# TensorE's program written out instead of looped over the images, in a four-stage convolution block

## What was changed

On TensorE alone, the hardware loop becomes a Python loop, so that five bodies stand one after the other in its program, with m a number in each. SyncE, ScalarE, VectorE and GpSimd keep their loops. The matmuls, their order and the semaphores' values stay the same.

```diff
@@ -863,7 +863,7 @@
             pe.wait_ge(zeroed, N_ZERO)
             pe.wait_ge(w_in, 16)
             body(-1)
-            with pe.Fori(0, B - 3) as m:
+            for m in range(B - 3):
                 body(m)
             body(B - 3)
             body(B - 2)
```

## The computation

```python
x = x + _L0_conv_ref(_gn(x), w_qkv, w_proj, b_proj, rel_pos_h, rel_pos_w)  # attention in 4x4 windows
x = x + _L1_conv_ref(_gn(x), weight)                                       # one 3x3 convolution
x = x + _L2_conv_ref(_gn(x), W, b)                                         # 16 cells, below
x = x + _L3_conv_ref(_gn(x), weight_int8, scale_weight, bias)              # 3x3 convolution, quantised input

def _cell(w, bias, ins):                  # third stage: a 4x4 grid of these
    x = jnp.concatenate(ins, axis=1)      # up to 3 x 16 channels
    y = relu(conv3x3(x, w) + bias)        # 48 channels out: right, up, down
    return jnp.split(y, 3, axis=1)
```

## Baseline

| what | value |
|---|---|
| time, median of 3 runs | 3408.66 us (3399.5 to 3409.45) |
| profiled execution: time, span | 3410.37 us, 3408.5 us |
| TensorE (PE) busy, instructions | 2939.4 us (86%), 39580 matmuls |
| VectorE (DVE) busy | 2238.6 us (66%) |
| ScalarE (ACT) busy | 2071.0 us (61%) |
| mean granted TensorE clock | 0.943 |
| DMA queue q8, kind "instruction" | 320 packets, 5.24 MB |

### One profiled run, no edit

How to read it: one execution, slowest core, us unless ns; L and a number is a source line. 1 busy time by engine, 2 the same in 40 slices (tenths; PEclk the granted TensorE clock), 3 DMA queues, 4 the chain that set the end, 5 groups by cost and what they waited for, 6 DMA issues and landing times.

```text
span 3408.5 us, 87866 instructions
## 1 busy us (share of the span) xinstructions
PE 2939.4 (86%) x39580; PEld 1258.6 (37%) x39580; DVE 2238.6 (66%) x1962; ACT 2071.0 (61%) x2353; POOL 70.3 (2%) x163
## 2 busy tenths in 40 slices
PE   5775698988989899889988898989998999999943
PEld 5773233333333333333333333333333333333311
DVE  6565994779856994969676995789587961230013
ACT  1010976576757666666757675767667675767623
POOL 0001000000000000000000000000000000000000
PEclk9887898999989999999999999999999999999977
DMA  3011656576646756666737755575666664775566
GB/s 58 0 10 19 86 73 82 68 96 94 80 68 83 104 68 82 78 87 96 94 51 91 110 68 82 73 95 83 83 87 87 96 82 63 101 101 77 77 115 118
DMA packets 95703, 269.69 MB, mean 79 GB/s; under 512 B 79824, under 2 KB 80592, under 8 KB 83408
## 3 DMA queue, kind: packets, MB, share of 16 engines
q1 hardware_dynamic: 92240, 251.02, 54.4%
q0 software_dynamic: 3072, 12.85, 2.5%
HBM read 23.01 MB, written 12.85 MB: 11 GB/s over the span
## 4 chain that ended last, share of the span: by engine, by line
issue 62%; PE 26%; DVE 7%; DMA 1%; POOL 1%; ACT 1%; SPq 1%; POOLq 0%; DVEq 0%; ACTq 0%
PE conv_banks L800 12%; PE conv_banks L813 6%; PE conv_banks L833 5%; DVE half L975 2%; PE conv_banks L886 1%; DMA half<-half 1%; DVE score_max L1008 1%; ACT half L662 1%; DVE pair L985 1%; PE conv_banks L790 1%; PE side_banks L728 1%; DVE half L985 1%; POOL half L440 0%; DVE scores L1000 0%; DVE scores L998 0%
## 5 line engine op out<-in xcount | busy, mean ns | idle before, releaser
L662 ACT ACTIVATE pair<-conv_banks,b_cells 32x784 f32<-32x784 f32 x1340 | 1256.8, 938 | 618.8 <-PE conv_banks L813 533.5
L800 PE MATMUL conv_banks<-pair,w_cells 128*32 128x392 f32 x17664 | 1552.5, 501 | 13.3 <-ACT half L662 8.7
L813 PE MATMUL conv_banks<-half,w_cells 64*32 64x392 f32 x18432 | 903.2, 520 | 184.2 <-DVE half L985 42.3
L800 PEld LDWEIGHTS conv_banks<-pair,w_cells 128*32 128x32 f32 x17664 | 534.3, 109 | 972.8 <-issue 911.2
L662 ACT ACTIVATE half<-conv_banks,b_cells 32x392 f32<-32x392 f32 (+1 forms) x792 | 536.4, 677 | 184.5 <-PE conv_banks L813 149.3
L813 PEld LDWEIGHTS conv_banks<-half,w_cells 64*32 64x32 f32 x18432 | 343.9, 109 | 725.2 <-issue 698.0
L985 DVE TENSOR_SCALAR half<-conv_banks,b_cells 32x392 f32<-32x392 f32 x168 | 105.3, 626 | 259.2 <-PE conv_banks L813 256.6
L998 DVE TENSOR_TENSOR scores<-qkv 128x1792 f32<-128x1792 f32 x106 | 214.1, 2020 | 86.6 <-issue 48.7
L648 ACT ACTIVATE scores<-scores 128x1792 f32<-128x1792 f32 x106 | 180.1, 1699 | 112.6 <-DVE scores L1010 110.9
L985 DVE TENSOR_SCALAR pair<-conv_banks,b_cells 32x784 f32<-32x784 f32 x196 | 202.7, 1034 | 57.4 <-PE conv_banks L813 54.1
L1008 DVE TENSOR_REDUCE score_max<-scores 128x112 f32<-128x1792 f32 x106 | 214.1, 2020 | 9.8
(11 more groups left out here) (90 smaller groups left out, 1193.6 us busy)
## 6 DMA issues: line engine op xcount, KB each, us to landing
pair<-pair SPq DMA_DIRECT2D x384, 391.9 KB, 8.6
half<-half SPq DMA_DIRECT2D x288, 192.4 KB, 5.2
half<-half POOLq DMA_DIRECT2D x64, 192.4 KB, 8.8
x_block<-in_x SPq DMA_DIRECT2D x64, 98.0 KB, 5.8
stream<-in_x SPq DMA_DIRECT2D x64, 98.0 KB, 5.1
x_scratch<-stream SPq DMA_DIRECT2D x8, 784.0 KB, 6.3
pair<-x_scratch SPq DMA_DIRECT2D x8, 784.0 KB, 15.3
out_dram<-pair SPq DMA_DIRECT2D x32, 196.0 KB, 4.3
```

The costliest lines, as they stand in the source:

```text
L662: done = nc.scalar.activation(dst, src, ACT.Relu, bias=b_ap)
L800: done = nc.tensor.matmul(conv_ps[32 * q:32 * q + 32, n + b, 0:QN], w, P[row][:, QG * s:QG * (s + 1), QX * q + kx:QX * (q + 1) + kx], star ...
L813: done = nc.tensor.matmul(conv_ps[32 * q:32 * q + 32, n + h, 0:QN], w_all[rows, at:at + 32], T[rows, QG * u:QG * (u + 1), QX * q + kx:QX * ...
```

## Timing with the edit

New time over old: 0.9857, so faster.

| | before | written out |
|---|---|---|
| time, median of 4 runs | 3409.05 us (3399.5 to 3410.18) | 3358.36 us (3354.73 to 3361.19) |
| ratio, 95% interval | | 0.9857 (0.9836 to 0.9878) |
| profiled execution: time, span | 3410.37, 3408.5 us | 3354.73, 3352.9 us |
| mean granted TensorE clock | 0.943 | 0.948 |

The kernel is 50.7 us faster by the medians, 1.4%; by the interval, 42 to 56 us.

The account below looks back on a forecast made before the run. The prediction took TensorE to bound the kernel inside the loop. It summed 3408.66 - 42 (four turns) + 4 (ScalarE), less a little for register waits, to about 3368 us, range 3356 to 3386 us.

Parts of the forecast that it names:

- That TensorE bounds the kernel there: Inside the loop TensorE is busy nearly all the time and the other engines mostly wait for it.
- The price of a turn, 10.5 us: Where TensorE's loop turns back: 7.84 us gap plus 1.20 and 1.45 us of slow matmuls; four turns 42 us, all removed.
- VectorE has room: At its first emptying after the turn VectorE waited 21.45 us for TensorE, so it can take TensorE 10.5 us earlier.
- That ScalarE's own loop turn takes back 1 us of each turn, 4 in all: ScalarE's turn, hidden in 6.67 us idle, may delay its first emptying: up to 3 us a turn, put at 1.
- "A little" off for waits that no longer compute their values from a register: In the written-out bodies, waits without register arithmetic save a little, taken off the sum 3408.66 - 42 + 4 us.
- The rival, that code fetched from fresh addresses would stall TensorE: Two pauses per body, ten of 10.5 us against four, give about 3472 us; chance of slower by over 0.3%: 0.03.

## Looking back

### Why the prediction was right, and where it was off

The prediction was a kernel of 3368 us, between 3356 and 3386, by taking out the stops at the loop's turns. It took 3358.36 us, 50.7 us less than before where 41 us less were forecast.

**The main cause.** With its bodies in a loop, TensorE stopped at each of the four turns for 7.8 us, 31.4 us in all, and ran the matmuls behind each stop slowly at a granted clock of about 0.7, which cost 2.1 to 2.7 us more a turn. Together that is 42 of the 50.7 us. Six more go by the profiles to a short pause in the middle of each looped body, told below; the few that are left are within the noise, as the interval of the gain goes from 42 to 56 us. The stop at the turn is a wait for code: with a hint that names the branch's target ahead, and the loop kept, the four gaps shrank to 10.8 us and the kernel took 3384.05 us; with short loops of two trips at the same places, where the branch goes back one instruction, there was no gap and it took 3356.59 us. That such a stop costs its full length was shown by putting pauses back into the written-out program: gaps of 96.2 us gave 3464.91 us and gaps of 196.1 us gave 3565.51 us, which is 3358.4 us plus the gaps and 9 to 10 us of slow matmuls, to within 2 us.

**That TensorE bounds the kernel there: right.** The pauses that were put in show it from one side, the written-out program from the other.

**The price of a turn, 10.5 us: right in each part.** It was read from one turn, as a gap of 7.84 us and slow matmuls of 1.20 and 1.45 us in the two groups behind it; all four together cost 41.6 us. The gap and the slow matmuls are gone where the bodies stand one after the other: the two groups take 1.40 and 4.23 us, and the clock there is 1.00.

**VectorE has room: right.** Before its first emptying of a PSUM bank behind the turn it idled 21.45 us, and still 14.01 us with the program written out.

**That ScalarE's own loop turn takes back 1 us of each turn, 4 in all: over-sized.** That turn did hide in ScalarE's idle time: it showed up as 3.0 to 4.3 us without a releaser once TensorE came earlier. But TensorE can fill two units before it needs ScalarE. It waited for ScalarE before the third unit behind three of the four turns, 0.33, 0.57 and 0.33 us, 1.2 us in all.

**"A little" off for waits that no longer compute their values from a register, 2.7 us in the sum: the step that failed.** There was nothing to be had: with the bodies written out but each in a loop of one trip, so that the values still come from a register, the kernel took 3359.11 us. That the forecast of 41 us is so near to the 41.6 us of the turns is luck in this part: 2.8 us too much held back for ScalarE and 2.7 us too much expected of the registers cancel each other.

**What the prediction did not have: a pause in the middle of each looped body.** The loop's kernel loses 5 to 9 us that no turn accounts for. At the same place in each of its five looped bodies TensorE paused for 0.60 to 0.80 us with no releaser, and the three units around that pause took 8.0 to 8.2 us, where they took 6.7 to 7.1 us written out: 40.5 against 34.4 us in sum. Computing the waits from registers did not bring it back (34.2 us). With the branch hint it was 39.2 us, and with two bodies in the loop 36.4 us, most of the excess in the first body of each trip. So it goes with a loop that jumps far back; why it falls where it does was not tested. In the two profiles TensorE also waited 3.0 us less for the halo DMA ahead of the first convolution after the change, and the 48 instructions behind that wait took 2.6 us less. But other written-out kernels had up to 23.5 us of that DMA wait in all, as much as the 23.7 us of the kernel before, so that one pair of profiles does not make it a cause.

**The rival, that code fetched from fresh addresses would stall TensorE: did not happen.** Straight code of five more bodies left no gap where they join, and no pause without a releaser of over 0.34 us inside them. Nor was there more code to load: a looped body is loaded again on every trip, 320 packets before against 311 after.

### What to carry to other kernels

Look at the engine that bounds the kernel at the places where its loop turns: a gap that nobody released, once per turn, followed by matmuls that take up to twice as long, is time that writing the loop out gives back in full. Here it was up to 10.6 us a turn against bodies of 365 us, so it pays only where turns are many or the kernel is near its bound; on an engine with a few microseconds of slack the same turn costs next to nothing (ScalarE's: 1.2 us in all). Where the program would become too long, fewer turns with more in each, or a hint of the branch's target, bring part of it: with the hint the kernel gained 21 us, with one turn instead of four 39 us, and written out 46 to 51 us.

### What the runs showed of the hardware that was not expected

- A hint of the branch's target shortened the gap from 7.84 to between 2.4 and 3.0 us. A pause of 3.75 us came up 8 us behind the loop's end, where the branch was not taken; that the hint brought it was not tested.
- A far jump has no fixed price: 7.8 us with one body in the loop, 3.39 us with two.
- The gap of 3.39 us left the groups behind it at full speed in the kernel with two bodies, while one of 2.38 us slowed them in the hinted one (5.60 us instead of 4.23 for the same group): the length of the gap alone does not tell whether the clock falls.
- A trip of TensorE's loop around one semaphore increment takes 0.52 us when nothing else is in it.
- A loop that jumps far back also had a pause of up to 0.8 us at one fixed place in mid-body, with no releaser; it cost about 1.2 us a body and was absent in all kernels with the bodies written out.
